# B scaled into transposed delta x on VectorE, and depthwise taps as 64x64 blocks on TensorE, in a Mamba, attention and FFN block

## The diff under test

VectorE no longer builds six 128x128 diagonals of B in a visit. It copies six columns of B (tokens on the partitions) and, in six instructions a visit (`times_b`), multiplies the whole of `dtxT` (128x512) by one column each into `dtx_b`. TensorE then only transposes the 128x128 pieces of `dtx_b` into the bank: four transposes a unit in place of two matmuls of 256 columns.

`TILE` goes from 32 to 64, so that the Mamba convolution runs in 64x64 blocks. The FFN's three taps, which before were made half by full 128x128 diagonals on TensorE and half by ScalarE and VectorE, are all made on TensorE in 64x64 blocks, one bank for two chunks; ScalarE then applies Silu and the bias out of the bank. Three bursts of `keep_clock` matmuls (of zeros) are dropped, and some buffers are placed elsewhere.

```diff
-TILE = 32
+TILE = 64
 ORDER (pieces):
-    ("scale_x", 0), ("b_diagonals", 0), ("turn_dtx", 0), ("copy_spread", 0), ("copy_dtxT", 0), ("mask_off",),
+    ("scale_x", 0), ("b_columns", 0), ("turn_dtx", 0), ("copy_spread", 0), ("copy_dtxT", 0), ("times_b", 0, 0),
+    ("times_b", 0, 1), ("mask_off",), ("normalise", 1), ("unit_input", 0, 0), ("unit_decay", 0, 0), ("project_keys",),
...
+    ("project_values",), ("scan", 0, 0), ("copy_keys",), ("scan", 0, 1), ("times_b", 0, 2), ("project_z", 0),
+    ("copy_values",), ("scan", 0, 2), ("times_b", 0, 3), ("unit_decay", 0, 3), ("unit_input", 0, 4),
...
-    ("invert_sums", 1), ("dve_copy_probs", 1, 5), ("tap_first", 0), ("unscale", 0, 1), ("quantise_weights", 1, 1),
-    ("turn_recip", 1), ("turn_probs", 1, 7), ("copy_recip", 1), ("copy_probs", 1, 6), ("spread_recip", 1),
-    ("copy_probs", 1, 7), ("quantise_weights", 1, 2), ("middle_tap", 0, 2), ("weigh_values", 1, 1),
-    ("copy_recip_rows", 1), ("table", 12), ("normalise_o", 1), ("silu_first", 0), ("outer_taps", 0, 2),
-    ("project_o", 1), ("middle_tap", 0, 3), ("outer_taps", 0, 3), ("tap_first", 1), ("add_o", 1), ("silu_first", 1),
+    ("weigh_values", 1, 1), ("copy_recip_rows", 1), ("table", 12), ("silu_first", 0), ("silu_first", 1),
+    ("normalise_o", 1), ("project_o", 1), ("tap_first", 0), ("tap_first", 1), ("add_o", 1), ("root_2", 1),
...
 TensorE, unit_input:
-                if rank(s) == 0:
-                    pe.wait_ge(dtxT_copied, v + 1)
-                    pe.wait_ge(b_diag_ready, v + 1)
+                pe.wait_ge(dtx_b_ready, PE_N * v + 2 * pair(s) + 2)
...
                 for e in range(2):
-                    mm = pe.matmul(u_ps[g % 2][:, e * 2 * W:(e + 1) * 2 * W],
-                                   dtxT[v % 2][:, (chunk(s) + e) * P:(chunk(s) + e + 1) * P],
-                                   b_diag[v % 2][:, 2 * pair(s):2 * pair(s) + 2, :].rearrange("p n l -> p (n l)"),
-                                   start=(e == 0), stop=(e == 1 and tile(v) == 0), skip_group_check=True)
+                    for n in range(2):
+                        mm = pe.matmul(u_ps[g % 2][:, (2 * e + n) * W:(2 * e + n + 1) * W],
+                                       dtx_b[:, 2 * pair(s) + n, (chunk(s) + e) * P:(chunk(s) + e + 1) * P], ident[:, :],
+                                       start=(e == 0 and n == 0), stop=(e == 1 and n == 1 and tile(v) == 0),
+                                       is_transpose=True, skip_group_check=True)
 VectorE:
-            def b_diagonals(v):
-
-                after(ve, input_ready, PE_UNITS * (v - 1))
-                ve.wait_ge(rowsT_ready, v + 1)
-                nc.vector.tensor_tensor(b_diag[v % 2][:, :, :], ident[:, :].unsqueeze(1).to_broadcast([P, PE_N, P]),
-                                        rows_bank(v)[:, W:W + PE_N].unsqueeze(2).to_broadcast([P, PE_N, P]),
-                                        ALU.mult).then_inc(b_diag_ready, 1)
+            def b_columns_of(v):
+
+                ve.wait_ge(rowsT_ready, v + 1)
+                nc.vector.tensor_copy(b_columns[v % 2][:, :], rows_bank(v)[:, W:W + PE_N]).then_inc(b_columns_ready, 1)
+
+            def times_b(v, n):
+
+                ve.wait_ge(b_columns_ready, v + 1)
+                ve.wait_ge(dtxT_copied, v + 1)
+                if v:
+                    ve.wait_ge(input_ready, PE_UNITS * (v - 1) + n // 2 * 2 + 2)
+                nc.vector.tensor_scalar(dtx_b[:, n, :], dtxT[v % 2][:, :], b_columns[v % 2][:, n:n + 1], None,
+                                        ALU.mult).then_inc(dtx_b_ready, 1)
-            def outer_taps(t, c):
...
 TensorE, the FFN's taps:
+            def taps_of(t, c):
+
+                at = settled(t)
+                for odd in range(2):
+                    for k in range(TAPS):
+                        for i in range(GRID):
+                            for turn in range(2):
+                                e, j = c * KH // 2 + 2 * turn + odd, (i + turn) % GRID
+                                rows_of = slice(i * TILE, (i + 1) * TILE)
+                                mm = pe.matmul(tap_bank(t, e)[j * TILE:(j + 1) * TILE, tap_at(t, e)],
+                                               ffn_diag[rows_of, e * TAPS + k, :], hidden[rows_of, e, at.start + k:at.stop + k],
+                                               start=(k == 0), stop=(k == TAPS - 1))
+                return mm
...
             def tap(c):
...
-                for e in (2 * c, 2 * c + 1):
-                    for k in range(TAPS):
-                        mm = pe.matmul(d_bank[c][:, e % 2 * n:(e % 2 + 1) * n], ffn_diag[:, e * TAPS + k, :],
-                                       hidden[:, e, at.start + k:at.stop + k], start=(k == 0), stop=(k == TAPS - 1))
-                mm.then_inc(tapped, 1)
+                pe.wait_ge(hidden_ready, 2 * TILES - 1 + c)
+                pe.wait_ge(silu_ready, 2)
+                if c:
+                    pe.wait_ge(peak_step, 1)
+                taps_of(TILES - 1, c).then_inc(tapped, 1)
 ScalarE:
-            def middle_tap(t, c):
...
-            def silu_hidden(t):
...
+            def silus_of(t, c):
+
+                for e in range(c * KH // 2, (c + 1) * KH // 2):
+                    a = nc.scalar.activation(y[:, e, settled(t)], tap_bank(t, e)[:, tap_at(t, e)], ACT.Silu,
+                                             bias=taps[:, e, TAPS:TAPS + 1])
+                a.then_inc(silu_ready, 1)
```

More of the change, by code:

```diff
@@ L106 @@
[L106 to L110, removed]
@@ new lines @@
+    ("copy_hT", 1), ("mean_weights", 0), ("weigh", 0, 1), ("unit_decay", 0, 5), ("scan", 0, 4), ("times_b", 0, 4),
+    ("project_x", 1, 0), ("project_x", 1, 1), ("weigh", 0, 2), ("unit_decay", 0, 6), ("invert_mean", 0),
+    ("weigh", 0, 0), ("quantise_weights", 0, 0), ("unit_decay", 0, 7), ("unit_input", 0, 6), ("unit_input", 0, 7),
+    ("add_unit", 0, 0), ("copy_x", 1, 0), ("scan", 0, 5), ("times_b", 0, 5), ("add_unit", 0, 1), ("copy_x", 1, 1),
+    ("unit_decay", 0, 8), ("quantise_weights", 0, 1), ("unit_input", 0, 9), ("unit_decay", 0, 9), ("convolve", 1, 0),
@@ new lines @@
+    ("convolve", 1, 1), ("scan", 0, 6), ("table", 3), ("quantise_weights", 0, 2), ("weigh", 0, 4), ("add_unit", 0, 2),
+    ("silus", 1), ("project_rows", 1), ("weigh", 0, 3), ("silu_z", 0), ("scan", 0, 7), ("unit_input", 0, 8),
+    ("copy_rows", 1), ("weigh", 0, 5), ("table", 4), ("project_dt", 1), ("scan", 0, 8), ("unit_input", 0, 10),
+    ("add_unit", 0, 3), ("softplus", 1), ("scan", 0, 9), ("add_unit", 0, 4), ("table", 5), ("first_exponents", 1),
+    ("turn_rows", 1), ("add_unit", 0, 5), ("scale_x", 1), ("unit_input", 0, 12), ("first_decays", 1), ("weigh", 0, 6),
@@ L133 @@
-    ("unit_decay", 1, 8), ("unit_input", 1, 8), ("add_carry", 1, 5), ("root", 2), ("scan", 1, 5), ("unit_input", 1, 7),
+    ("add_unit", 0, 11), ("copy_dtxT", 1), ("scan", 0, 15), ("times_b", 1, 0), ("times_b", 1, 1), ("unit_input", 1, 1),
+    ("unit_decay", 1, 1), ("unit_input", 1, 0), ("weigh", 0, 14), ("unit_input", 1, 2), ("unit_decay", 1, 2),
+    ("add_unit", 0, 12), ("copy_z", 1), ("unit_input", 1, 3), ("scan", 1, 0), ("add_carry", 1, 1),
+    ("unit_decay", 1, 3), ("add_carry", 1, 2), ("weigh", 0, 13), ("skip", 1), ("scan", 1, 1), ("times_b", 1, 2),
@@ new lines @@
+    ("weigh", 0, 15), ("add_unit", 0, 13), ("scan", 1, 2), ("times_b", 1, 3), ("unit_decay", 1, 4),
+    ("add_unit", 0, 14), ("weigh", 1, 1), ("add_unit", 0, 15), ("weigh", 1, 0), ("unit_decay", 1, 5), ("gate", 0),
+    ("add_unit", 1, 0), ("unit_input", 1, 4), ("scan", 1, 3), ("turn_gated", 0), ("add_unit", 1, 1), ("copy_gated", 0),
+    ("carry_over", 1, 1), ("weigh", 1, 3), ("unit_decay", 1, 6), ("project_out", 0), ("add_carry", 1, 4),
+    ("unit_input", 1, 5), ("scan", 1, 4), ("times_b", 1, 4), ("carry_over", 1, 2), ("unit_decay", 1, 7),
@@ L134 @@
+    ("unit_input", 1, 6), ("weigh", 1, 2), ("add_out", 0), ("statistics", 2), ("unit_decay", 1, 8),
+    ("unit_input", 1, 8), ("add_carry", 1, 5), ("root", 2), ("scan", 1, 5), ("times_b", 1, 5), ("unit_input", 1, 7),
     ("normalise", 2), ("scan", 1, 6), ("turn_x", 2), ("add_unit", 1, 2), ("copy_hT", 2), ("add_carry", 1, 7),
@@ L166 @@
[L166 to L169, removed]
+    ("copy_dtxT", 2), ("unit_decay", 2, 0), ("scan", 1, 15), ("times_b", 2, 0), ("times_b", 2, 1), ("weigh", 1, 13),
@@ new lines @@
+    ("add_unit", 1, 12), ("unit_input", 2, 0), ("unit_decay", 2, 1), ("weigh", 1, 14), ("weigh", 1, 15),
+    ("add_unit", 1, 13), ("scan", 2, 0), ("add_unit", 1, 14), ("unit_decay", 2, 2), ("unit_input", 2, 1),
+    ("add_unit", 1, 15), ("unit_input", 2, 3), ("gate", 1), ("unit_input", 2, 2), ("scan", 2, 1), ("times_b", 2, 2),
+    ("turn_gated", 1), ("copy_gated", 1), ("copy_z", 2), ("unit_decay", 2, 3), ("unit_input", 2, 4),
+    ("project_out", 1), ("scan", 2, 2), ("times_b", 2, 3), ("unit_decay", 2, 4), ("weigh", 2, 1), ("weigh", 2, 0),
@@ new lines @@
```

(79 more changed lines are left out.)

205 lines of the change are left out of this document (58 added, 147 removed).

## The program it belongs to

```python
# x: (8, 256, 256). Two Mamba layers, then cross attention, then a quantised FFN.
def mamba(x, ...):                       # D_INNER 512, D_STATE 16, D_CONV 4
    xc, z = split(x @ in_w.T)
    xc = silu(sum(xp[:, k:k + L] * cw[:, k] for k in range(4)) + cb)   # depthwise, causal
    dt, Bm, Cm = split(xc @ xp_w.T, [16, 32])
    dt = softplus(dt @ dtp_w.T + dtp_b)
    dA = exp(dt[..., None] * -exp(A_log))
    dBu = (dt * xc)[..., None] * Bm[:, :, None, :]      # delta x times B, per channel and state
    h = dA_t * h + dBu_t;  y_t = sum_n h * C_t          # scan over the tokens
    return ((y + xc * Dp) * silu(z)) @ out_w.T
def ffn(x, ...):                         # D_HIDDEN 1024
    h = bit_linear(x, w1)
    h = depthwise_conv1d(h, conv_w, conv_b)             # 3 taps, padding 1
    return bit_linear(silu(h), w2)                      # activations quantised per token
x = layernorm(x + mamba_layers(x))
x = layernorm(x + cross_attention(x, ctx, mask))        # 16 heads of 16
x = layernorm(x + ffn(x))
```

## The kernel as it stood

| | |
|---|---|
| time, median of 2 runs | 225.17 us |
| the profiled execution | 225.47 us |
| its span on the slowest core (core 4) | 223.7 us |
| TensorE matmuls busy | 197.3 us (88%), 1649 instructions |
| VectorE busy | 166.6 us (74%) |
| ScalarE busy | 151.6 us (68%) |
| GpSimd busy | 123.9 us (55%) |
| B diagonals on VectorE (three of the four visits) | 2.8 us, mean 950 ns |
| convolution matmuls, 32x32 blocks | 9.1 us, 512 instructions |
| FFN tap matmuls of the first tile | 12 + 12 instructions, 1.6 + 1.5 us |

### Profiler output for the unedited kernel

How to read it: one execution, slowest core, us unless ns; L and a number is a source line. 1 busy time by engine, 2 the same in 40 slices (tenths; PEclk the granted TensorE clock), 3 DMA queues, 4 the chain that set the end, 5 groups by cost and what they waited for, 6 DMA issues and landing times.

```text
span 223.7 us, 4619 instructions; the slowest of 8 cores (211.7 to 223.7 us)
## 1 busy us (share of the span) xinstructions
PE 197.3 (88%) x1649; PEld 148.9 (67%) x1649; DVE 166.6 (74%) x282; ACT 151.6 (68%) x446; POOL 123.9 (55%) x161
## 2 busy tenths in 40 slices
PE   4699998998997899899998888899999999968880
PEld 1566796677876678787787676567775558646640
DVE  1146699889988378989837988798466788786865
ACT  2567999799678798679988944997543286822400
POOL 3324467899889948979877869897403000000002
PEclk9999988888888888888888888888888888996996
DMA  5983999678000048000009200000000000000001
GB/s 124 297 273 61 216 292 291 235 233 251 14 0 0 6 89 220 0 0 3 3 7 173 85 3 0 0 0 3 0 0 0 3 1 1 3 0 3 0 0 47
DMA packets 8154, 16.44 MB, mean 73 GB/s; under 512 B 914, under 2 KB 5666, under 8 KB 7620
## 3 DMA queue, kind: packets, MB, share of 16 engines
q1 hardware_dynamic: 7716, 15.83, 25.9%
q10 hardware_dynamic: 416, 0.32, 0.5%
HBM read 15.82 MB, written 0.33 MB: 72 GB/s over the span
## 4 chain that ended last, share of the span: by engine, by line
PE 69%; DVE 11%; ACT 9%; issue 5%; POOL 3%; DMA 2%; POOLq 0%; ACTq 0%; DVEq 0%
PE y_ps L900 11%; PE u_ps L879 8%; PE bank L926 3%; PE y_ps L1024 3%; PE y_ps L794 3%; PE u_ps L729 3%; PE bank L998 2%; PE bank L831 2%; PE bank L803 2%; DVE state L1466 2%; ACT d_ps L1289 2%; PE bank L773 2%; PE y_ps L729 2%; PE bank L1010 2%; PE bank L754 2%
## 5 line engine op out<-in xcount | busy, mean ns | idle before, releaser
L1874 POOL TENSOR_TENSOR u_sb<-dtx,b_rows 128x512 f32<-128x512 f32 x40 | 52.0, 1304 | 15.0 <-DVE state L1466 8.0
L1898 POOL TENSOR_TENSOR weighted<-state,c_rows 128x512 f32<-128x512 f32 x40 | 51.5, 1296 | 12.2 <-PE y_ps L900 9.4
L1466 DVE TENSOR_TENSOR_SCAN state<-d_ps,u_sb 128x512 f32<-128x512 f32 x40 | 48.0, 1210 | 5.4 <-POOL u_sb L1886 3.6
L1289 ACT ACTIVATE d_ps<-dt,negA 128x127 f32<-128x127 f32 x160 | 48.6, 356 | 1.9 <-DVE state L1466 1.9
L900 PE MATMUL y_ps<-ident,weighted 128*128 128x128 f32 x256 | 40.8, 309 | 1.0 <-POOL weighted L1898 0.9
L900 PEld LDWEIGHTS y_ps<-ident,weighted 128*128 128x128 f32 x256 | 33.8, 157 | 5.7 <-issue 1.9
L1912 POOL TENSOR_TENSOR ln_rstd<-ln_var,minus_half 128x1 f32<-128x1 f32 x8 | 4.9, 616 | 57.7 <-DVE ln_var L1551 57.7
L1466 DVE TENSOR_TENSOR_SCAN u_ps<-decay,u_ps 128x512 f32<-128x512 f32 x24 | 29.2, 1219 | 4.9 <-ACT decay L1289 2.2
L879 PE MATMUL u_ps<-b_diag,dtxT 128*128 128x256 f32 x96 | 30.1, 444 | 2.3 <-DVE weighted L1480 1.6
L1289 ACT ACTIVATE decay<-dt,negA 128x127 f32<-128x127 f32 x96 | 30.4, 391 | 0.0
L879 PEld LDWEIGHTS u_ps<-b_diag,dtxT 128*128 128x128 f32 x96 | 19.4, 220 | 8.1 <-DVE weighted L1480 2.4
(11 more groups left out here) (252 smaller groups left out, 346.7 us busy)
## 6 DMA issues: line engine op xcount, KB each, us to landing
c_rows<-bc_rows_dram SPq DMA_DIRECT2D x4, 1024.0 KB, 9.6
state<-in_ffn_w SPq DMA_DIRECT2D x2, 1024.0 KB, 10.8
b_rows<-bc_rows_dram SPq DMA_DIRECT2D x2, 640.0 KB, 5.5
w_mix<-in_w_mix SPq DMA_DIRECT2D x2, 512.0 KB, 10.7
w_out<-in_w_out SPq DMA_DIRECT2D x2, 512.0 KB, 15.6
b_rows<-bc_rows_dram SPq DMA_DIRECT2D x2, 384.0 KB, 6.9
ffn_diag<-in_ffn_diag SPq DMA_DIRECT2D x1, 768.0 KB, 9.4
w_in<-in_w_in SPq DMA_DIRECT2D x1, 572.0 KB, 12.4
```

Of the source, the lines that this page charges most:

```text
L1289: a = nc.scalar.activation(hold(g)[0][:, e, n, 1:], dt[v % 2][:, chunk(s) + e, 1:], ACT.Exp, scale=negA[layer(v)][:, chunk(s) + e, k:k + 1])
L1466: nc.vector.tensor_tensor_scan(into, decays, u, 0.0, ALU.mult, ALU.add).then_inc(scanned, 1)
L1874: nc.gpsimd.tensor_tensor(u_sb[g % INPUTS][:, :, :, :], dtx[v % 2][:, chunk(s):chunk(s) + 2, :].unsqueeze(2).to_broadcast([P, 2, 2, W]), b ...
L1898: nc.gpsimd.tensor_tensor(weighted[g % RING][:, :, :, :], state[:, slot(s), :, :].rearrange("p (e n) l -> p e n l", e=2), c_rows[v % 2][:, ...
```

## Expected

TensorE was taken to bound the slow cores in the four visits, at clock 0.81, with VectorE close behind. The terms 5.5 - 3 + 4, about 6.5 to 7 us won, gave 218.3 us, range 212.5 to 223.5.

## Timing with the edit

New time over old: 1.029, so slower.

The changed kernel takes 232.18 us, the median of 11 runs (231.25 to 237.91), against 225.76 us for the kernel before (10 runs, 224.49 to 232.57). The ratio is 1.029, with a 95% interval of 1.025 to 1.033: slower by 2.9%, above the upper end of the forecast range. The ratio is taken over the runs in which no die of the chip was in its slower state, so it is not exactly that of the medians. The profiled execution took 232.03 us, its span on core 4 was 230.3 us.

A forecast was written before the change was run, and what follows sets the result against it.

The forecast's parts named there:

- TensorE's saving: Unit inputs in the four visits: 24 units take 12.5 us off TensorE, of which 5.5 us shows in the time.
- the factor: Share of TensorE work saved in the visits that shows as time: about 0.45 of each microsecond, from cores 2 and 4.
- VectorE's price, 3 us: Scalings in the visits: 9.6 us less 3.8 us for diagonals, 5.8 us more on VectorE, half returning as 3 us.
- The first two scalings at a visit's start: Scalings standing between the copy of dtxT and a visit's first transposes, where diagonals stood beside it; no size given.
- a chance to rise: Granted clock: if less TensorE work also lifts it, the time goes towards 213 us.
- The FFN, 4 us: FFN: first tile's taps 1.5 us, attention's addition 1.3 us, second tile's taps 1.2 us; 4 us won in all.
- The convolutions in 64x64 blocks: Mamba convolution: half the instructions but fewer running together; counted as nothing.
- The way to be slower, 229 us: Scalings nearer 0.7 us, in front of scans, add 13 us against 9.5 saved; slower by over 2% had chance 0.08.
- The sum: Whole kernel: 5.5 - 3 + 4, about 6.5 to 7 us won, giving 218.3 us.

## Afterwards

### Why the prediction was wrong

The change forms delta x times B by scaling on VectorE and transposing on TensorE in place of matmuls with diagonals, and makes the FFN's taps in blocks on TensorE alone. 218.3 us was forecast, from 225.2 us; it takes 232.18 us (ratio 1.029, interval 1.025 to 1.033).

The main cause: the scalings take 17.7 us of VectorE, an engine that was already busy for 83% (slowest core) to 88% (core 2, near full clock) of the stretch from 30 to 150 us before the change, and the first two of each visit stand ahead of its first scan. With the diagonals put back, and all else as changed, cores at a mean clock of 0.95 to 0.99 took 211.9 us (213.6 before); with the first two states by diagonals and four scaled, 217.2 us; with all six scaled (and zeros for TensorE to multiply while it waits), 226.6 us. So near full clock the first pair costs 9.4 us and the other four 5.3 us. On cores near 0.86, which are mostly the slowest, it was 220.4, 221.6 (one core) and 230.9 us: there the first pair, 9.3 us, is nearly the whole loss.

- **TensorE's saving: about right for slow-clocked cores, with luck in the factor.** 12.5 us of TensorE work was to give 5.5 us, about 0.45 of each microsecond. The factor set 12 us of span between two cores against some 26 us of TensorE work; their busy times in the trace differ by 20.5 us (197.3 and 176.8), which would have made it 0.59. Where four of six states had the light form and their scalings were cut to one column in the last three visits, cores at a clock near 0.86 gained 3.5 us over the diagonals. The 16 light units save 16 x 0.52 = 8.3 us of TensorE work, so that is about 0.42 of each, while VectorE had 2.7 us more to do. Cores near full clock showed no gain (212.1 and 211.9 us); with VectorE 88% busy and TensorE 84% there, TensorE is not the only bound, but what its saving alone is worth is not shown.
- **VectorE's price, 3 us: this step failed.** It was made of two errors. The scaling was put at 0.4 us from a 2048-element one of 1.2 us. Its median is 464 ns, but its mean is 751 ns, because one that meets GpSimd's multiplications takes up to 1495 ns. This held at each visit's start, where the second scaling took 1.48 to 1.49 us; read from PSUM instead, the two took at most 751 ns each, and the kernel 229.88 us. VectorE was so to gain 5.8 us of work and gained 13.7 us (busy 160.8 us with the diagonals put back, 174.5 us changed). And half of the added time was taken as what it costs, wherever it stands. With sixteen scalings added that nobody waited for, 10.6 to 11.2 us, cores took 4.1 us more at the low clock and 10.7 us more near full clock, a fall of their clock included.
- **The first two scalings at a visit's start: named, and given no price.** The prediction saw that they stand between the copy of dtxT and the first transposes, and left them out of the sum. VectorE also has the last scan in front of them and the next first scan behind them. On the slowest core the three gaps between visits grew by 6.8 us, 6.0 us of which are the scalings themselves, while the scans waited only 1.1 us for TensorE; the first scan of all starts 2.4 us later, though not on every core. That makes 9.2 us, more than the 6.9 us that were to be won net. This is the term that turned the sign.
- **The clock was given a chance to rise, outside the sum; it fell.** TensorE had less to do, but in gaps: 2.9 us of waiting, then 6.8 us at 0.50, the 1.2 GHz level. The mean clock of the slowest core went from 0.848 to 0.835, and that of the best from 0.998 to 0.952. Filling the wait with matmuls of zeros moved the falls and won nothing (232.27 us), and the gaps between visits stayed as long where the clock was held at 1.00: they are VectorE's. The clock's own share stays open. In the kernel before, cores at 0.90 to 0.95 took 217.8 us (four cores) against 212.0 us above 0.99 (forty), so an estimate for a core that fell so far is up to 6 us of the 17 us that core 2 lost.
- **The FFN, 4 us: right in mechanism, too large on most cores.** The part after the last scan fell from 65.7 to 61.4 us on the slowest core, and from 60.6 to 58.5 us between two fast-clocked ones. With the old unit inputs and the new FFN together, cores took 1.7 to 2.8 us less than before. The attention's addition came 1.35 us closer behind its matmul (1.3 us forecast) and the second tile's taps gave 1.5 us (1.2 us); the first tile's taps, 1.5 us, were probably not won in full, as both halves now stand behind the output projection, 2.8 us in one piece.
- **The convolutions in 64x64 blocks, counted as nothing: right.** 9.0 us of matmuls against 9.1 us, with half the instructions.
- **The way to be slower, 229 us, was the one that came.** It asked for scalings near 0.7 us in front of scans; they took 0.75 us. It had let the other gains come in whole, and the time is 3 us above it.
- **The sum.** 5.5 - 3 + 4 is 6.5 us, or 218.7 us; 218.3 us took 6.9 us. That is small beside the miss.

The Trainium skill, SBUF — State Buffer, "Who interferes with whom", says that a two-port VectorE instruction of the `tensor_scalar` kind and a GpSimd instruction shut each other out of a shared pair of ports for a whole instruction, whichever starts first. The trace agrees: a scaling took 464 ns where it began first and up to 1495 ns where a GpSimd multiplication of 1.3 us was under way, and a multiplication that began during a scaling took up to 1.50 us. The Trainium skill, VectorE: DVE Perf Modes, "Why PSUM operands drop a tier", has such an instruction lose the two-port mode when it reads PSUM. The trace agrees there too: 742 ns, and never longer than 751 ns.

### What to carry to other kernels

Price a new step by where it stands before pricing its length: follow the chain from the last work of one stage to the first of the next, with every in-order engine on it. If another engine is to take work from the bound one, the form that needs it first should keep the old way. Here, the first two of six states by diagonals gave back 9 us of the loss. A fast VectorE instruction such as this scaling (464 or up to 1495 ns) has two durations where GpSimd is busy; take the mean from a stretch where both run, not from one where GpSimd is idle. And a kernel whose cores run at different clocks has two bounds: a saving on TensorE showed on those at a clock near 0.86 only (3.5 us), a cost on VectorE on all, most on those near full clock (10.7 us against 4.1 us).

### What the runs showed of the hardware

- One scaling of 128x512 float32 on VectorE took about 460 ns, or up to 1497 ns with a GpSimd multiplication already under way; the eight out of PSUM took 725 to 751 ns. GpSimd's multiplications took 1.26 to 1.29 us, and up to 1.50 us when a scaling was under way.
- On core 4, at 0.81, the granted clock fell to 0.50 after 2.3 us with 0.11 us of TensorE work and stayed there for 6.8 us while TensorE was 90% busy; on core 0, at 1.00, it fell to 0.50 after 2.0 us without any and stayed for 6.8 us at 86% busy.
- The best core's mean clock went from 0.998 to 0.952 with less TensorE work in more gaps; with the diagonals put back it was 1.000, and with sixteen scalings added to that, TensorE's work unchanged, 0.980.
- 64x64 blocks did the same convolution as fast as 32x32 ones: 64 instructions in 2.34 us against 128 in 2.34 to 2.35 us.
